# Crossbar DMA transposes in place of TensorE transposes for split queries and keys, in a fused cross-attention and mixture kernel

## What was changed

The transposes of queries and keys, with their copies on ScalarE, are gone. SyncE issues two crossbar DMA transposes a batch instead, each of 128 x 1024 f16, from `tokst` straight to `qst` and to `kT`. They and the four placing DMAs stand in the same queue as the row-maxima stores: key transpose behind the store of step 1, query transpose behind that of step 3, placing behind that of step 5. `qst` and `kz` have three buffers instead of two, `kT` two instead of one; to make room, `t1`, `t2` and `rot` become one tile whose memory also holds `raw_wsg`, and the loads of the shared expert's weights change their order. The loop over the periods of attention is written out, where before ten of its periods ran in a loop of five turns with two periods each; the weight semaphores become one for each pair. Nothing is changed in the mixture stage but that.

```diff
@@ -59,17 +59,16 @@
 class Batch:
 
 
-    def __init__(self, half, par):
-        self.half, self.par = half + par // 2, par % 2
-        self.n = 2 * self.half + self.par
+    def __init__(self, n):
+        self.n, self.half, self.par, self.third, self.turn = n, n // 2, n % 2, n % 3, n // 3
 
     def __add__(self, k):
-        return Batch(self.half, self.par + k) if k >= 0 or self.par + k >= 0 else Batch(self.half - 1, self.par + k + 2)
+        return Batch(self.n + k)
 
 
 def at_least(eng, sem, count):
 
-    if not isinstance(count, int) or count > 0:
+    if count > 0:
         eng.wait_ge(sem, count)
 
 
...
@@ -186,13 +183,12 @@
         CT = [sb(f"CT{i}", [P, DC]) for i in range(2)]
         xn = sb("xn", [P, D])
         xcT = [sb(f"xcT{i}", [P, 3, P]) for i in range(2)]
-        t1 = sb("t1", [P, 2 * D])
-        t2 = sb("t2", [P, 2 * D])
-        rot = sb("rot", [P, 2 * D])
+        turned = sb("turned", [P, 3, 2 * D])
+        t1, t2, rot = (turned[:, i, :] for i in range(3))
         tokst = [sb(f"tokst{i}", [P, 2, NH, SLOT], F16) for i in range(2)]
-        qst = [sb(f"qst{i}", [P, QUADS, P], F16) for i in range(2)]
-        kT = sb("kT", [P, QUADS, P], F16)
-        kz = [sb(f"kz{i}", [P, 4, QUADS, P], F16) for i in range(2)]
+        qst = [sb(f"qst{i}", [P, QUADS, P], F16) for i in range(3)]
+        kT = [sb(f"kT{i}", [P, QUADS, P], F16) for i in range(2)]
+        kz = [sb(f"kz{i}", [P, 4, QUADS, P], F16) for i in range(3)]
         V = [sb(f"V{i}", [P, NH * SLOT + SLOT]) for i in range(2)]
         Vh = [v[:, :].rearrange("p (f x) -> p f x", f=2)[:, :, 0:NH // 2 * SLOT].rearrange("p f (h s) -> p f h s", s=SLOT) for v in V]
         mx = [sb(f"mx{i}", [P, P], F16) for i in range(2)]
@@ -208,7 +204,7 @@
         nb1 = sb("nb1", [P, NB, 1])
         ang = sb("ang", [P, 2, NB, 2, 2])
         turns = sb("turns", [P, 2, NB, 2, 2])
-        raw_wsg = sb("raw_wsg", [P, DK, 2 * SHARED])
+        raw_wsg = turned[:, :, :].rearrange("p a n -> p (a n)")[:, 0:DK * 2 * SHARED].rearrange("p (c n) -> p c n", c=DK)
         RC = sb("RC", [P, NB, 4, 2])
         RS = sb("RS", [P, NB, 4, 2])
 
@@ -227,8 +223,8 @@
         xcT_mm, xcT_ok = sem("xcT_mm"), sem("xcT_ok")
         qk_mm, rope_ok, tokst_ok = sem("qk_mm"), sem("rope_ok"), sem("tokst_ok")
         rot_ok, hi_ok = ([sem(f"{n}_{w}") for w in "qk"] for n in ("rot_ok", "hi_ok"))
-        qstT_mm, kstT_mm, qst_ok, kT_ok = sem("qstT_mm"), sem("kstT_mm"), sem("qst_ok"), sem("kT_ok")
-        kz_in = [sem(f"kz_in{i}") for i in range(2)]
+        kT_in = [sem(f"kT_in{i}") for i in range(2)]
+        qst_in, kz_in = ([sem(f"{n}_in{i}") for i in range(3)] for n in ("qst", "kz"))
         v_mm, v_ok = sem("v_mm"), sem("v_ok")
         s_mm, max_ok, mxT_mm, mxs_ok = sem("s_mm"), sem("max_ok"), sem("mxT_mm"), sem("mxs_ok")
         mr_in = [sem(f"mr_in{i}") for i in range(2)]
@@ -242,17 +238,12 @@
 
 
 
-            for n in range(-3, 2):
-                period(Batch(n // 2, n % 2))
-            with eng.Fori(0, 5) as i:
-                for u in range(2):
-                    period(Batch(i, 2 + u))
-            for n in range(12, NB + 1):
-                period(Batch(n // 2, n % 2))
+            for n in range(-3, NB + 1):
+                period(Batch(n))
 
         def inside(b, lo=0, hi=NB - 1):
 
-            return not isinstance(b.n, int) or lo <= b.n <= hi
+            return lo <= b.n <= hi
 
         def split(eng, m):
 
@@ -263,6 +254,10 @@
                 eng.tensor_tensor(rot[:, part], t1[:, part], t2[:, part], ALU.add).then_inc(rot_ok[w], 1)
             for w in (1, 0):
                 eng.wait_ge(consts2, 6)
+                if m.n >= 2 and w:
+                    eng.wait_ge(kT_in[m.par], 16 * m.half)
+                if m.n >= 2 and not w:
+                    eng.wait_ge(qst_in[(m.n - 2) % 3], 16 * ((m.n - 2) // 3 + 1))
 
                 at_least(eng, rot_ok[w], m.n + 1)
                 hi = tokst[m.par][:, w, :, 0:HD]
@@ -290,30 +285,50 @@
                     sp.dma_start(WO[:, :, :], wout.rearrange("(c p) n -> p c n", p=P)).then_inc(w_in, 16)
                     sp.dma_start(BO[:, :], bout.rearrange("(a n) -> a n", a=1).broadcast_to([P, D])).then_inc(bo_in, 16)
 
+            def turn_keys(m):
+
+                sp.wait_ge(tokst_ok, 2 * m.n + 1)
+                if m.n >= 2:
+                    sp.wait_ge(kz_in[(m.n - 2) % 3], 64 * ((m.n - 2) // 3 + 1))
+                sp.dma_start_transpose(kT[m.par][:, :, :], tokst[m.par][:, 1, :, :].rearrange("p h s -> p (h s)")).then_inc(kT_in[m.par], 16)
+
+            def turn_queries(m):
+
+                sp.wait_ge(tokst_ok, 2 * m.n + 2)
+                if m.n >= 3:
+                    sp.wait_ge(st_mm, QUADS * (m.n - 2))
+                sp.dma_start_transpose(qst[m.third][:, :, :], tokst[m.par][:, 0, :, :].rearrange("p h s -> p (h s)")).then_inc(qst_in[m.third], 16)
+
+            def place_keys(m):
+
+                if m.n < 3:
+                    sp.wait_ge(kz_zero, m.n + 1)
+                else:
+                    sp.wait_ge(st_mm, QUADS * (m.n - 2))
+                sp.wait_ge(kT_in[m.par], 16 * (m.half + 1))
+                for j in range(4):
+                    sp.dma_start(kz[m.third][32 * j:32 * j + 32, j, :, :],
+                                 kT[m.par][32 * j:32 * j + 32, :, :]).then_inc(kz_in[m.third], 16)
+
             def period(b):
-                m1, m4 = b + 1, b + 4
-                if inside(m1):
-
-
-                    if isinstance(b.n, int) and b.n < 1:
-                        sp.wait_ge(kz_zero, 2)
-                        sp.wait_ge(kT_ok, m1.n + 1)
-                    else:
-                        sp.wait_ge(exp_ok, QUADS * b.n)
-                    for j in range(4):
-                        sp.dma_start(kz[m1.par][32 * j:32 * j + 32, j, :, :],
-                                     kT[32 * j:32 * j + 32, :, :]).then_inc(kz_in[m1.par], 16)
+                m1, m2, m4 = b + 1, b + 2, b + 4
                 for g in (1, 3, 5, 7):
                     who, half = (b, (g + 3) // 2) if g < 5 else (m1, (g - 5) // 2)
                     if inside(who):
                         k = 4 * who.n + half
                         sp.wait_ge(mxs_ok, k + 1)
-                        sp.dma_start(qst[who.par][MAXROW:P:SLOT, 2 * half:2 * half + 2, :],
+                        sp.dma_start(qst[who.third][MAXROW:P:SLOT, 2 * half:2 * half + 2, :],
                                      mxs[half % 2][:, :]).then_inc(mr_in[half % 2], 16)
                     if g == 1 and inside(m4):
                         at_least(sp, xcT_mm, m4.n - 1)
                         sp.wait_ge(consts, 2)
                         sp.dma_start(CT[m4.par][:, :], ctx_in[m4.n]).then_inc(ctx_in_s[m4.par], 16)
+                    if g == 1 and inside(m2):
+                        turn_keys(m2)
+                    if g == 3 and inside(m2):
+                        turn_queries(m2)
+                    if g == 5 and inside(m2):
+                        place_keys(m2)
             periods(sp, period)
 
 
@@ -346,10 +361,10 @@
             def period(b):
                 if inside(b + 3):
                     add_bias(b + 3)
-                    if isinstance(b.n, int) and b.n == -3:
-                        for i in range(2):
+                    if b.n == -3:
+                        for i in range(3):
                             pool.memset(kz[i][:, :, :, :].rearrange("p j q t -> p (j q t)").bitcast(F32), 0.0).then_inc(kz_zero, 1)
-                    if not (isinstance(b.n, int) and b.n == -3):
+                    if b.n != -3:
                         split(pool, b + 3)
             periods(pool, period)
 
...
@@ -391,32 +406,25 @@
                         act.copy(Vh[m1.par][:, :, :, 0:HD], M0[:, 0:D].rearrange("p (f h d) -> p f h d", f=2, d=HD)).then_inc(v_ok, 1)
                     if g == 0 and inside(m3):
                         evac_xcT(m3)
-                    if g == 1 and inside(m1):
-                            at_least(act, qstT_mm, m1.n + 1)
-                            at_least(act, st_mm, QUADS * b.n)
-                            act.copy(qst[m1.par][:, :, :], M0[:, :].bitcast(F16).rearrange("p (q t) -> p q t", q=QUADS)).then_inc(qst_ok, 1)
                     if g == 2 and inside(o):
                         evac_OT(o)
                     if g == 4 and inside(m4):
                         norm(m4)
-                    if g == 4 and isinstance(b.n, int) and b.n == -1:
+                    if g == 4 and b.n == -1:
                         std(4, NB, 1)
 
-                    if g in (1, 4, 6) and not isinstance(b.n, int):
+                    if g in (1, 4, 6) and 2 <= b.n < 2 + RESIDENT:
                         ring.load_first(act, b.n - 2, (1, 4, 6).index(g))
-                    if g in (3, 6) and isinstance(b.n, int) and 12 <= b.n < 12 + ahead.PARTS // 2:
-                        ahead.load(act, 2 * (b.n - 12) + g // 6, raw_wsg)
```

(62 more changed lines are left out.)

## The program it belongs to

```python
def xattn(x, ctx, pos):                       # x: (16, 128, 256), ctx: (16, 128, 128)
    q = (x @ Wq).reshape(b, n, 32, 8)
    k, v = jnp.split(ctx @ Wkv, 2, axis=-1)   # each reshaped to 32 heads of 8
    q, k = apply_axial_rope(q, pos), apply_axial_rope(k, pos)
    logits = jnp.einsum('bqhd,bkhd->bhqk', q, k) / np.sqrt(8)
    attn = jnp.einsum('bhqk,bkhd->bqhd', softmax(logits), v)
    return attn.reshape(b, n, 256) @ Wout + bout

x = x + xattn(layernorm(x), ctx, pos)
h = layernorm(x)
logits = h @ gate_w.T                         # 3 of 8 groups kept, then softmax and top 6 of 32
out = sum over the six experts e of
      16 * prob_e * (silu(h @ Wg_e) * (h @ Wu_e)) @ Wd_e   # the first 48 tokens of each expert
out = out + (silu(h @ Wsg) * (h @ Wsu)) @ Wsd
return x + out
```

## Where the time went without the edit

| | before |
|---|---|
| median of three runs | 393.77 us (393.2 to 395.98) |
| span of the profiled execution | 390.8 us |
| TensorE matmul busy | 325.1 us (83%) |
| TensorE weight load busy | 217.2 us (56%) |
| VectorE busy | 241.2 us (62%) |
| ScalarE busy | 202.1 us (52%) |
| GpSimd busy | 146.9 us (38%) |
| DMA | 37.93 MB, mean 97 GB/s |
| instructions | 9518 |

### One profiled run, no edit

How to read it: one execution, slowest core, us unless ns; L and a number is a source line. 1 busy time by engine, 2 the same in 40 slices (tenths; PEclk the granted TensorE clock), 3 DMA queues, 4 the chain that set the end, 5 groups by cost and what they waited for, 6 DMA issues and landing times. The chain is left out here.

```text
span 390.8 us, 9518 instructions
## 1 busy us (share of the span) xinstructions
PE 325.1 (83%) x3094; PEld 217.2 (56%) x3094; DVE 241.2 (62%) x667; ACT 202.1 (52%) x390; POOL 146.9 (38%) x239
## 2 busy tenths in 40 slices
PE   0768999999999999999977387978998986999930
PEld 0436676767777776777655233454765753444420
DVE  4395778677677777778665445899741168444410
ACT  3236776767867777876766473643223432233310
POOL 4544443324444333444000400264588300444460
PEclk9986999999999999999999669999999899999985
DMA  7411104435444453533200033011133554933345
GB/s 180 150 34 36 30 20 136 113 107 145 120 120 125 111 141 109 142 106 93 61 22 2 14 133 129 1 29 54 55 92 91 164 166 142 304 60 38 47 47 215
DMA packets 33293, 37.93 MB, mean 97 GB/s; under 512 B 7808, under 2 KB 27568, under 8 KB 33200
## 3 DMA queue, kind: packets, MB, share of 16 engines
q1 hardware_dynamic: 22610, 22.03, 19.2%
q10 hardware_dynamic: 8030, 11.93, 10.5%
q0 software_dynamic: 2624, 3.61, 5.7%
HBM read 26.36 MB, written 8.96 MB: 90 GB/s over the span
## 5 line engine op out<-in xcount | busy, mean ns | idle before, releaser
L386 ACT ACTIVATE pw<-bank 128x512 f32<-128x512 f32 x128 | 76.7, 600 | 45.7 <-PE bank L617 34.8
L493 DVE TENSOR_REDUCE mx<-bank 128x4 f16<-128x512 f32 x128 | 87.2, 684 | 16.4 <-PE bank L593 15.8
L263 POOL TENSOR_TENSOR rot<-t 128x256 f32<-128x256 f32 x30 | 21.2, 726 | 93.1 <-DVE t L486 93.1
L606 PE MATMUL bank<-qst,kz 128*128 128x128 f16 x512 | 50.0, 221 | 4.1 <-DMA qst<-mxs 3.5
L593 PE MATMUL bank<-kz,qst 128*128 128x512 f16 x128 | 49.4, 387 | 1.8 <-issue 1.3
L606 PEld LDWEIGHTS bank<-qst,kz 128*128 128x128 f16 x512 | 37.4, 99 | 17.2 <-DMA qst<-mxs 6.3
L927 POOL DMA_INDIRECT acc<-ac,dst x16 | 23.6, 1472 | 43.4 <-ACT ac L1005 33.4
L617 PE MATMUL bank<-pw,V 128*32 128x128 f32 x1024 | 34.7, 276 | 0.0
L1253 PE MATMUL mbank<-hT,WSG 128*128 128x512 f16 (+1 forms) x144 | 32.0, 379 | 0.0
L617 PEld LDWEIGHTS bank<-pw,V 128*32 128x32 f32 x1024 | 25.9, 109 | 9.0 <-issue 6.8
L500 DVE COPY mxs<-bank 8x128 f16<-8x128 f16 x64 | 13.2, 207 | 23.6 <-PE bank L597 23.5
(11 more groups left out here) (195 smaller groups left out, 620.9 us busy)
## 6 DMA issues: line engine op xcount, KB each, us to landing
ring_gu<-in_L_ffn_w_gate_up ACTq DMA_DIRECT2D x20, 352.0 KB
kz<-kT SPq DMA_DIRECT2D x64, 64.0 KB, 2.0
ring_dn<-in_L_ffn_w_down ACTq DMA_DIRECT2D x10, 352.0 KB
ring_gu<-in_L_ffn_w_gate_up SPq DMA_DIRECT2D x8, 352.0 KB
X<-in_x SPq DMA_DIRECT2D x4, 512.0 KB, 7.3
table<-ac SPq DMA_DIRECT2D x8, 256.0 KB, 2.1
acc<-X SPq DMA_DIRECT2D x4, 512.0 KB, 3.1
out<-acc SPq DMA_DIRECT2D x4, 512.0 KB, 5.6
```

Source lines behind the costliest of these rows:

```text
L263: eng.tensor_tensor(rot[:, part], t1[:, part], t2[:, part], ALU.add).then_inc(rot_ok[w], 1)
L386: act.activation(pw[g % 4][:, :], STB[g % 2][:, :], ACT.Exp, scale=SCALE).then_inc(exp_ok, 1)
L493: dve.tensor_reduce(mx[u // 2 % 2][:, u % 2:8:2], SB[u % 2][:, :].rearrange("p (j t) -> p j t", j=4), axis=AX.X, op=ALU.max, negate=True). ...
L606: ins = pe.matmul(STB[g % 2][:, j * P:j * P + P], kz[m.par][:, j, g, :], qst[m.par][:, g, :], start=True, stop=True)
```

## On the chip

Slower: a run takes 4.8% more time than it did.

The changed kernel is slower: 418.32 us, median of four runs (409.7 to 424.0), against 394.29 us for the kernel before measured with it. The ratio is 1.0481, with a 95% interval of 1.04 to 1.0562. The profiled execution took 422.51 us (span 420.8 us), and two of the four runs, this one among them, are left out of the ratio as disturbed, so the sizes read from its trace (30.0 us of span) are larger than what the ratio says (about 19 us).

The account below looks back on a forecast made before the run. The prediction took TensorE as the bound in attention: 393.8 us, less 19.5 us for removed transposes, plus 9.6 us of new waiting for row-maxima stores, gave 383.9 us. It forecast 384 us, range 372 to 401.

Parts of the forecast that it names:

- The main cause: In SyncE's queue, two 256 KB crossbar transposes a batch join the row-maxima stores, which were expected to land later.
- the give-back: New waiting in attention for row-maxima stores behind the DMA transposes: 0.6 us a batch, 9.6 us in all.
- The prediction's rival: SyncE's queue: transposes delay two row-maxima stores a batch over 1 us each; 32 us, about 406 us; slower by over 1%: 0.22.
- The saving: On TensorE in attention, 16 transposes fewer a batch: 1.22 us a batch, 19.5 us over 16 batches.
- TensorE sets the pace: In attention, between 100 and 120 us, TensorE bounds: busy 19.17 of 20 us at full granted clock.
- writing out the loop costs nothing: The loop over attention's periods, written out, was put at nothing in the forecast time.
- relief of ScalarE counts for nothing: Key copy (12.1 us for 12 batches) and equal query copy leave ScalarE, not the bound; counted as nothing.

## Review

### Why the prediction was wrong

It forecast 384 us, 2.5% faster, in a range of 372 to 401 us. The kernel took 418 us in the median (409.7 to 424.0) and is slower, ratio 1.0481. The sizes of the changed kernel below come from its profiled execution, which took 422.51 us.

- **The main cause** was named, and its size was missed. Two transfers of 256 KB a batch now stand in SyncE's queue ahead of a 2 KB store of row maxima, while ScalarE's queue loads expert weights through the same DMA engines. In one period that store reached TensorE 6.2 us after its issue; the one that TensorE waited for in the kernel before took 3.1 us. In the nine periods of attention with weight loads TensorE waited 28.2 us for such stores, where it had waited 3.5 us, and ran at a lower clock behind the long waits.
- **Both halves are needed.** With 27 of the 30 weight loads of attention left out, the changed kernel took 386.01 us, with 1.8 us of such waits in nine periods; in the period in which the last three loads ran, one store made TensorE wait 3.44 us. With the transposes in ScalarE's queue, so that SyncE's held only the stores, the placing copies and the context loads, it took 395.18 us, with 10.1 us of waits. With plain copies of the same 256 KB in place of the transposes it took 410.11 us, with 22.4 us of waits, so the crossbar isn't the cause.
- **The step that failed: the give-back.** The prediction put the new waiting for the row-maxima stores at 0.6 us a batch, 9.6 us in all. Measured over the whole span it is 35.2 - 3.5 = 31.7 us; in the nine periods with weight loads it is (28.2 - 3.5) / 9 = 2.7 us a batch. The prediction took the latency of a placing copy (2.0 us to landing) as a guide to what a queue would add, and didn't ask what was in flight in the other queue at the same steps. It also judged by the store of step 1 (a period has eight steps, 0 to 7), which in the kernel before stood right behind the placing copies. The late one is that of step 5, behind both transposes: 25.9 of the 28.2 us are waits for it, 2.75 to 5.5 us in six of the nine periods. The prediction's rival, two stores a batch late by over 1 us each, 32 us and about 406 us in all, had the mechanism and nearly the size of the waits, but not which store, and its time left out the clock.
- **A term left out: the clock.** Behind the wait of 4.25 us TensorE was granted 0.54 of its clock for the next 6 us. Up to the next load of context (one a period) the same work takes 3.75 us at full clock, behind waits of 1.59 us and less, and 5.0 to 6.3 us at 0.54 to 0.68 of it behind the six long waits. In nine periods the changed kernel's TensorE is busy 104.46 us; with the weight loads left out, the same instructions take 93.53 us at full clock. That is 10.9 us, 1.2 us a batch, on top of the waits, and it alone eats what the transposes gave. Not every wait costs this: with the plain copies, one of 3.02 us was followed by full clock, and with the weight loads issued later, one of 1.86 us by 0.65.
- **The saving was over-counted.** 1.22 us a batch came from busy times in groups. A matmul's recorded time runs on after the next has begun: in the kernel before, eight transposes are recorded with 0.61 us from 104.68 us, and the next group starts at 105.13 us, after 0.45 us; the other eight, from 111.02 us, also held the next group up for 0.45 us. The two groups hold up TensorE for 0.9 us a batch, 14.4 us in all, not 19.5 us. In the changed kernel without its weight loads, a period of 10.81 us against 11.53 us gained 0.72 us, and that run has less DMA traffic than the kernel before as well.

```profile
104.68 0.61 PE L571 MATMUL bank<-identh,tokst 128*128 128x128 f16 x8
105.13 0.65 PE L560 MATMUL bank<-WKV,xcT 128*128 128x256 f32 x2
```

- **The sum with these sizes** is an estimate: 393.8 - 14.4 + 31.7 + 10.9 = 422.0 us, against the 422.51 us of the profiled execution. The executions of 409.7 and 414.14 us must have lost less; no trace of them shows in which term.
- **Right:** that in the kernel before TensorE sets the pace (busy 98.70 of 103.74 us in nine periods), and that writing out the loop costs nothing: the kernel before with its loop written out took 393.53 us, ratio 1.0008. That relief of ScalarE counts for nothing fits the gain of 0.72 us a batch without weight loads, which is under the 0.9 us of TensorE alone; no run isolates it.

The Trainium skill, page "DMA: Bandwidth & Descriptors", section "Issuing engines are not separate DMA queues", says that DMAs from different engines share the same 16 DMA engines and interleave, and that issuing from several saves only issue time. The weight loads slowing the other queue's stores agree with the sharing (28.2 us of waits with them, 1.8 us without). But moving the transposes to the other queue gave back nearly all of the loss (ratio 1.0015 against 1.0481), while plain copies in the first queue, issued in 0.54 us, gave nearly none (1.0451). For a small urgent transfer the choice of queue did more than save issue time, and here the measurement decides.

What stays open is how a store's 6.2 us divide between packets served ahead of it and a completion held back. The same page, section "Queues, rings and completion order", says that a completion signal lands only after all earlier writes of its DMA engine, of other queues too. The trace fits that as far as it goes: from 120 to 125 us, right after the late store's arrival, the DMA engines move next to nothing, so the backlog was gone when the store was reported. No run separates the two. Two more runs are missing: the stores in a queue of their own with the transposes left where they are, and the kernel before without its weight loads, beside which the 386.01 us could be judged.

### What to carry to other kernels

Before moving work from a busy engine to DMA, list the small transfers on whose landing the bounding engine waits, and what will be ahead of them in their queue and in flight beside them; where their slack is already zero, give bulk transfers another queue. Here that brought the time back to that of the kernel before (1.0015) and not below it. Count a transfer that makes TensorE wait for some microseconds twice, as the wait and as the slower clock that mostly followed it here. Take the saving of removed matmuls from the start of the group to the start of the next one, not from recorded busy time.

### What the runs showed of the hardware

- By the estimate from the queue's shares, a crossbar transpose of 128 x 1024 f16 took 1.7 us of all sixteen DMA engines, 256 KB at about 155 GB/s (1.6 us in the run without weight loads); a plain copy of that size took 0.7 us, about 350 GB/s. The Trainium skill, page "Advanced Engine Details and Errata", section "X-Bar Transpose (TRN2)", says that transposes are as fast as regular DMAs and expects 350 to 400 GB/s; by these runs the plain copy reaches that and the transpose doesn't. The transposes go with 33,792 more packets of under 512 B over the span (41,600 against 7,808).
- That slower rate hardly mattered for the time (ratio 1.0481 with transposes, 1.0451 with plain copies): with either the second logits wait for the stores, 28.2 and 22.4 us in nine periods.
- Landing of a query transpose: 3.1 us with the weight loads left out, 5.2 us beside them.
